# Routed results of a mixture-of-experts layer scattered by token choice instead of gathered by place

**Profile.** The page is one execution under the profiler, slowest core; times in us unless marked ns, Lnnn a source line. Parts: engine busy times, 40 slices in busy tenths (PEclk is TensorE's granted clock), DMA queues, the critical chain, the costliest instruction groups (busy, mean ns, idle before and its releaser), DMA issues. The chain is left out here.

```text
span 1057.1 us, 16471 instructions
## 1 busy us (share of the span) xinstructions
PE 781.7 (74%) x5202; PEld 718.6 (68%) x5203; DVE 557.7 (53%) x1438; ACT 395.8 (37%) x1005; POOL 312.1 (30%) x417
## 2 busy tenths in 40 slices
PE   4768768988785368798698698796277669999900
PEld 2657767978774327798697698795266669999800
DVE  6447587786774443616625735534554544444423
ACT  4214666776776024113113114101244434444400
POOL 7103466474557134012112102000274000000075
PEclk9656988989898558767777687685588989999955
DMA  5682563545400400001000000001555411111163
GB/s 180 220 171 92 132 158 83 122 141 146 88 18 16 145 5 11 1 1 47 1 1 30 17 1 16 16 1 31 167 183 167 141 50 56 56 52 56 45 198 104
DMA packets 58443, 83.59 MB, mean 79 GB/s; under 512 B 10904, under 2 KB 48100, under 8 KB 58384
## 3 DMA queue, kind: packets, MB, share of 16 engines
q1 hardware_dynamic: 53632, 71.72, 24.5%
q0 software_dynamic: 4032, 10.23, 3.1%
q10 hardware_dynamic: 720, 0.89, 0.3%
HBM read 47.95 MB, written 34.67 MB: 78 GB/s over the span
## 5 line engine op out<-in xcount | busy, mean ns | idle before, releaser
L2400 POOL DMA_INDIRECT c_YK<-sc_expert_out,c_pos x32 | 33.3, 1041 | 206.9 <-PEq L2383 197.4
L1539 POOL TENSOR_TENSOR b_GLO<-b_G,b_GHI 128x256 fp32r<-128x256 f32 x48 | 35.0, 733 | 184.2 <-ACT b_GHI L1611 184.1
L475 POOL TENSOR_TENSOR a_PL<-a_PF,a_PH 98x240 fp32r<-98x240 f32 x96 | 59.4, 640 | 87.9 <-ACT a_PH L609 61.8
L179 PE MATMUL PS<-c_WG,c_XH 128*128 (+1 forms) x224 | 82.1, 367 | 4.3 <-DVE c_XS L2190 3.1
L2321 PE MATMUL PS<-c_WD,c_HH 128*128 (+1 forms) x336 | 68.4, 282 | 20.5 <-DVE c_HL L2195 20.5
L2321 PEld LDWEIGHTS PS<-c_WD,c_HH 128*128 128x128 f32 x336 | 58.1, 201 | 23.0 <-DVE c_HL L2195 22.2
L2202 DVE TENSOR_TENSOR c_H<-PS,c_SG 128x384 f32<-128x384 f32 x56 | 31.0, 555 | 80.9 <-PE PS L179 80.3
L734 DVE TENSOR_TENSOR a_PL<-a_PF,a_PH 98x784 fp32r<-98x784 f32 x48 | 54.9, 1143 | 9.9 <-ACT a_PH L609 9.7
L179 PE MATMUL PS<-c_WG,c_XS 128*128 (+1 forms) x224 | 59.5, 347 | 0.0
L1611 ACT ACTIVATE b_G<-PS,b_b 128x256 f32<-128x256 f32 x48 | 23.9, 498 | 88.6 <-PE PS L179 88.6
L2153 ACT ACTIVATE c_Y<-PS 128x192 f32<-128x192 f32 x56 | 18.5, 331 | 93.2 <-PE PS L2321 93.2
(11 more groups left out here) (348 smaller groups left out, 2562.8 us busy)
## 6 DMA issues: line engine op xcount, KB each, us to landing
c_rawg<-in_c_gu SPq DMA_DIRECT2D x9, 768.0 KB, 4.3
a_QA<-sc_rel SPq DMA_DIRECT2D x16, 336.0 KB
c_XT<-sc_sorted SPq DMA_DIRECT2D x56, 96.0 KB, 2.0
sc_expert_out<-c_Y SPq DMA_DIRECT2D x56, 96.0 KB, 1.6
a_QA<-sc_qk SPq DMA_DIRECT2D x16, 288.0 KB
a_KA<-sc_qk SPq DMA_DIRECT2D x16, 288.0 KB
sc_sorted<-z_zeros POOLq DMA_DIRECT2D x4, 960.0 KB, 9.6
sc_qk<-a_QKH SPq DMA_DIRECT2D x4, 768.0 KB, 3.8
```

Of the source, the lines that this page charges most:

```text
L179: ins = nc.tensor.matmul(out, a, b, start=(n == 0), stop=(n == len(terms) - 1 and not more))
L475: ins = pool.tensor_tensor(PL[0:rows, s % 2, cols], PF[0:rows, s % 2, cols], PH[0:rows, s % 2, cols].bitcast(F32), ALU.subtract)
L1539: pool.tensor_tensor(GLO[:, m, tokens(u)], G[:, k % 4, :], GHI[:, m, tokens(u)].bitcast(F32), ALU.subtract)\
L2400: pool.indirect_dma_start(YK[k][:, t, :], None, YSd, bass.IndirectOffsetOnAxis(ap=pos[:, t, k:k + 1], axis=0))\
```

**Starting point.**

| what | value |
|---|---|
| median of 3 runs | 1058.67 us (1057.15 to 1063.89) |
| profiled execution, its own time | 1058.88 us |
| its span | 1057.1 us |
| TensorE matmul busy | 781.7 us (74%) |
| VectorE busy | 557.7 us (53%) |
| ScalarE busy | 395.8 us (37%) |
| GpSimd busy | 312.1 us (30%) |
| mean granted clock of TensorE | 0.794 |

**Reference program.**

```python
def _L1_ffn_ref(x, Wg_s, Wu_s, Wd_s, Wg_r, Wu_r, Wd_r, W_router, expert_bias):
    xf = x.reshape(-1, D)                       # 2048 x 192
    g_s = silu(einsum('td,edf->etf', xf, Wg_s))
    u_s = einsum('td,edf->etf', xf, Wu_s)
    shared_out = einsum('etf,efd->td', g_s * u_s, Wd_s)
    logits = xf @ W_router + expert_bias
    top_vals, top_idx = jax.lax.top_k(logits, 2)
    rw = softmax(top_vals, axis=-1)
    combine = zeros((T, E)).at[arange(T)[:, None], top_idx].set(rw)
    g_r = silu(einsum('td,edf->etf', xf, Wg_r))
    u_r = einsum('td,edf->etf', xf, Wu_r)
    out_e = einsum('etf,efd->etd', g_r * u_r, Wd_r)
    routed_out = einsum('etd,te->td', out_e, combine)
    return shared_out + routed_out
...
t = t + _L1_ffn_ref(_ln_t(t), ...)
```

**Patch.** The places of each token's two choices are turned round into a map from sorted row to choice: 32 small indirect DMAs write the choice numbers into `choice_of_row` (first filled with rows that no token uses), and the map is loaded into `ids`. In the routed steps GpSimd, no longer SyncE, takes each result out of `Y` by an indirect DMA to the row of its choice in `routed_out`, and releases the buffers of a step when both have landed. The residual and the shared results are loaded by SyncE at the start of the routed steps, and GpSimd adds them in four parts. The last block loads the routed results with eight plain DMAs.

```diff
@@ -1978,7 +1978,7 @@
 FT = FF // P
 
-def experts(nc, ctx0, PS, T, X3d, LGd, XSd, YSd, out, zeroed):
+def experts(nc, ctx0, PS, T, X3d, LGd, XSd, YSd, YRd, MAPd, out, zeroed):
 
     with ExitStack() as kept:
@@ -1998,6 +1998,15 @@
         pos = sb("pos", [P, NTT, NCH], I32)
         wts = sb("wts", [P, 3, NTT])
+        X3 = sb("X3", [P, NTT, C])
+        SH = sb("SH", [P, NTT, C])
+        HN = X3
+        NQ = 4
+        TQ = NTT // NQ
+        x3_in, sh_in, sums, ended = sem("residual_in"), sem("shared_in"), sem("sums_ok"), sem("sums_out")
+        residual_ok = sem("residual_plus_shared")
+        placed = [sem(f"results_placed{s}") for s in range(2)]
+        mapped, ids_in, places_ok = sem("choices_by_place"), sem("choices_of_rows"), sem("map_places_ok")
         chain = Chain(ctx0, nc, "c_dve_chain")
         scattered, pos_ok, wts_ok = sem("tokens_sorted"), sem("places_ok"), sem("weights_of_choices")
         with ExitStack() as stack:
@@ -2020,7 +2029,10 @@
             cmp = sb("cmp", [P, NRT, E])
             emf = sb("emf", [P, NRT])
             emap = sb("emap", [P, NRT], I32)
-            HN = sb("HN", [P, NTT, C])
+            choice = sb("choice", [P, NTT, NCH], I32)
+            ids = sb("ids", [P, NRT], I32)
+            place = lgt[:, :, 0:NCH].bitcast(I32)
+            tile_i, tile_f, scaled = (eq[:, :, n * NCH:(n + 1) * NCH] for n in range(3))
             WG = sb("WG", [P, 4, (E + 1) * 2 * FF], F32R)
             WD = sb("WD", [P, 2, FT, (E + 1) * C], F32R)
             rawg = sb("rawg", [P, 2, 2 * FF])
@@ -2044,7 +2056,7 @@
                 sig(n, 2) for n in ("t_ps", "x_hi", "x_lo", "gate_ps", "up_ps", "silu_ok", "h_ok", "ht_ps", "h_hi", "h_lo", "down_ps", "y_ok"))
             x_in = [sig(f"x_in{s}", 16) for s in range(2)]
             y_out = [sig(f"y_out{s}", 16) for s in range(2)]
-            NLOAD = 3
+            NLOAD = 4
             SHARED, STEPS = NTT // 2, (NTT + NRT) // 2
@@ -2060,6 +2072,7 @@
                     sp.dma_start(ident[:, :], T["ident"]).then_inc(loaded, 16)
                     sp.dma_start(tri[:, :, :], T["c_tri"]).then_inc(loaded, 16)
                     sp.dma_start(iota[:, :], T["c_iota"]).then_inc(loaded, 16)
+                    sp.dma_start(choice[:, :, :].bitcast(F32), T["c_choice"]).then_inc(loaded, 16)
                     sp.dma_start(rawg[:, :, :], T["c_gu"][E]).then_inc(w_in, 16)
                     sp.dma_start(rawd[:, :, :], T["c_d"][E]).then_inc(w_in, 16)
@@ -2097,11 +2110,13 @@
                     store_tiles(SHARED - 2)
                     load_tiles(SHARED + 1)
                     store_tiles(SHARED - 1)
+
+                    sp.dma_start(X3[:, :, :], X3d.rearrange("(t p) c -> p t c", p=P)).then_inc(x3_in, 16)
+                    for s in range(2):
+                        y_out[s].wait_abs(sp, 16 * SHARED)
+                    sp.dma_start(SH[:, :, :], YSd.rearrange("(t p) c -> p t c", p=P)).then_inc(sh_in, 16)
                     with sp.Fori(SHARED, STEPS - 2) as it:
                         load_tiles(it + 2)
-                        store_tiles(it)
-                    for it in range(STEPS - 2, STEPS):
-                        store_tiles(it)
                     for s in range(2):
                         y_out[s].wait_abs(sp, 16 * STEPS)
@@ -2109,13 +2124,39 @@
                 def _(pool):
                     pool.memset(WG[C2:P, 3, :].bitcast(F32), 0.0).then_inc(padded, 1)
-                    pool.wait_ge(zeroed, 16 * ZERO_DMAS)
+                    pool.wait_ge(zeroed, 16 * CLEARED)
                     pool.wait_ge(hn_in, 16)
                     pool.wait_ge(pos_ok, 1)
                     for t in range(NTT):
                         for k in range(NCH):
                             pool.indirect_dma_start(XSd, bass.IndirectOffsetOnAxis(ap=pos[:, t, k:k + 1], axis=0), HN[:, t, :], None)\
                                 .then_inc(scattered, 16)
+
+                    pool.wait_ge(places_ok, 1)
+                    pool.wait_ge(loaded, 16 * NLOAD)
+                    for t in range(NTT):
+                        for k in range(NCH):
+                            pool.indirect_dma_start(MAPd, bass.IndirectOffsetOnAxis(ap=place[:, t, k:k + 1], axis=0), choice[:, t, k:k + 1], None)\
+                                .then_inc(mapped, 16)
+                    pool.wait_ge(mapped, 16 * NCH * NTT)
+                    pool.dma_start(ids[:, :], MAPd.rearrange("(p t) c -> p (t c)", p=P)).then_inc(ids_in, 16)
+                    pool.wait_ge(ids_in, 16)
+
+                    for it in range(SHARED, STEPS):
+                        for s in range(2):
+                            n = 2 * (it - SHARED) + s
+                            y_ok.wait(pool, it, s + 1)
+                            pool.indirect_dma_start(YRd, bass.IndirectOffsetOnAxis(ap=ids[:, n:n + 1], axis=0), Y[:, s, :], None)\
+                                .then_inc(placed[s], 16)
+                        q = (it - SHARED - 6) // 2
+                        if 0 <= q < NQ and (it - SHARED) % 2 == 0:
+                            pool.wait_ge(x3_in, 16)
+                            pool.wait_ge(sh_in, 16)
+                            part = slice(q * TQ, (q + 1) * TQ)
+                            pool.tensor_tensor(SH[:, part, :], X3[:, part, :], SH[:, part, :], ALU.add).then_inc(residual_ok, 1)
+                        for s in range(2):
+                            pool.wait_ge(placed[s], 16 * (it - SHARED + 1))
+                            pool.sem_inc(y_out[s].sem, 16)
                 @block.scalar
                 def _(act):
@@ -2258,6 +2299,11 @@
                     chain(dve, dve.tensor_reduce(emf[:, :], cmp[:, :, :], AX.X, ALU.add))
                     dve.tensor_scalar(emap[:, :], emf[:, :], float(E - 1), None, ALU.min).then_inc(emap_ok, 1)
+                    chain(dve, dve.tensor_scalar(tile_i.bitcast(I32), pos[:, :, :], P.bit_length() - 1, None, ALU.arith_shift_right))
+                    dve.tensor_scalar(scaled, posf[:, :, :].rearrange("p k t -> p t k"), float(NRT), float(-NTT), ALU.mult, ALU.add)
+                    chain(dve, dve.tensor_copy(tile_f, tile_i.bitcast(I32)))
+                    dve.scalar_tensor_tensor(place, tile_f, float(1 - P * NRT), scaled, ALU.mult, ALU.add).then_inc(places_ok, 1)
+
                     dve.wait_ge(exped, 1)
                     chain(dve, dve.tensor_scalar(wts[:, 2, :], wts[:, 1, :], 1.0, None, ALU.add))
                     chain(dve, dve.reciprocal(wts[:, 0, :], wts[:, 2, :]))
@@ -2373,41 +2419,29 @@
 
         stack = kept
-        X3 = sb("X3", [P, NTT, C])
-        SH = sb("SH", [P, NTT, C])
         YK = [sb(f"YK{k}", [P, NTT, C]) for k in range(NCH)]
-        x3_in, sh_in, sums, ended = sem("residual_in"), sem("shared_in"), sem("sums_ok"), sem("sums_out")
-        NQ = 4
-        TQ = NTT // NQ
         gathered = [sem(f"results_in{q}") for q in range(NQ)]
         with nc.Block() as block:
             @block.sync
             def _(sp):
-                sp.dma_start(X3[:, :, :], X3d.rearrange("(t p) c -> p t c", p=P)).then_inc(x3_in, 16)
-                sp.dma_start(SH[:, :, :], YSd[0:NTT * P, :].rearrange("(t p) c -> p t c", p=P)).then_inc(sh_in, 16)
+                for q in range(NQ):
+                    for k in range(NCH):
+                        first_row = k * NTT * P + q * TQ * P
+                        sp.dma_start(YK[k][:, q * TQ:(q + 1) * TQ, :],
+                                     YRd[first_row:first_row + TQ * P, :].rearrange("(t p) c -> p t c", p=P)).then_inc(gathered[q], 16)
                 for q in range(NQ):
                     sp.wait_ge(sums, TQ * (q + 1))
                     sp.dma_start(out.rearrange("(t p) c -> p t c", p=P)[:, q * TQ:(q + 1) * TQ, :],
                                  X3[:, q * TQ:(q + 1) * TQ, :]).then_inc(ended, 16)
                 sp.wait_ge(ended, 16 * NQ)
-            @block.gpsimd
-            def _(pool):
-                pool.wait_ge(pos_ok, 1)
-                for t in range(NTT):
-                    for k in range(NCH):
-                        pool.indirect_dma_start(YK[k][:, t, :], None, YSd, bass.IndirectOffsetOnAxis(ap=pos[:, t, k:k + 1], axis=0))\
-                            .then_inc(gathered[t // TQ], 16)
-
             @block.vector
             def _(dve):
-                dve.wait_ge(x3_in, 16)
-                dve.wait_ge(sh_in, 16)
                 dve.wait_ge(wts_ok, 1)
-                chain(dve, dve.tensor_tensor(SH[:, :, :], X3[:, :, :], SH[:, :, :], ALU.add))
+                dve.wait_ge(residual_ok, NQ)
                 for q in range(NQ):
-                    dve.wait_ge(gathered[q], 16 * NCH * TQ)
+                    dve.wait_ge(gathered[q], 16 * NCH)
                     for t in range(q * TQ, (q + 1) * TQ):
                         ins = dve.scalar_tensor_tensor(SH[:, t, :], YK[0][:, t, :], wts[:, 0, t:t + 1], SH[:, t, :], ALU.mult, ALU.add)
                     chain(dve, ins)
@@ -2422,15 +2456,18 @@
```

(21 more changed lines are left out.)

**Effect.** Change in run time: -1.1%.

| kernel | median | runs | ratio to before, 95% interval |
|---|---|---|---|
| changed, first measurement | 1051.1 us (1041.56 to 1057.56) | 4, before 1061.28 us | 0.9894 [0.9849, 0.9938] |
| changed, measured again | 1048.19 us (1041.52 to 1059.23) | 10, before 1055.67 us | 0.9935 [0.9895, 0.9975] |

The change made the kernel 0.7 to 1.1% faster, 7 to 11 us by the two ratios, where about 25 us were forecast and the range ended at 1048.

A forecast was written before the change was run, and what follows sets the result against it. TensorE was taken to pace the routed steps at 7.2 us each, GpSimd's 32 gathers to bound the 51 us last block. Sum: 1058.7 - 32 + 5 + 1.7, about 1033.5 us, range 1024 to 1048.

The forecast's parts named there:

- The end without gathers: Last block: without GpSimd's 32 gathers the tail is 12 + 2.8 + 3.1 + 1.5, about 19 us instead of 51, 32 us saved.
- The hand-over to the last block: Between routed steps and last block: the last scatter lands about 1.5 us later than the plain store did.
- The stall for the tokens of the third routed step: Third routed step's tokens queue behind 3.1 MB of loads taking 10 to 12 us; TensorE stalls once, about 5 us.
- The routed steps keep their pace: Routed steps: the second scatter frees buffers near 894.8, next write at 895.70; 0.9 us left, no stall expected.
- The map, forecast 1 to 2 us of contention: Before routed steps: 32 small scatters, 40 us, end some 10 us before first routed result; traffic beside weight loads costs 1 to 2 us.

**Why the prediction was wrong in size.**

The forecast of a faster kernel was right, and 25 us of gain was more than twice what was measured (7 to 11 us). The main cause: of the 31 us gained in the last block, two costs took 20 back. GpSimd's drain of 8.6 us, which ran hidden before and now stands between the steps and the last block, was not foreseen; a stall of TensorE for token loads behind 3.1 MB was priced at 5 us and cost 11. That is 15 us more than the forecast had for them, and takes its 25 us to about 10.

- **The end without gathers, forecast 32 us saved.** The step said that 3.1 MB of plain loads, the last quarter's sums and the last store take about 19 us instead of 51. In the changed kernel 19.8 us pass from the first of these loads to the end. With GpSimd's drain left out, the last result leaves PSUM 23.1 us before the end, against 53.9 us in the kernel before: 30.8 us saved. The size was right, though not the limit, so the agreement is in part luck. The loads were taken to set the pace, with 12 us, and one quarter of sums to follow; instead the first quarter is in after 5.7 us and VectorE then works without a pause on four quarters of 2.8 us each, 16.8 us in place of 14.8.
- **The hand-over to the last block: the term that was missing.** The prediction gave it 1.5 us for the scatter's later landing, and that part was about right: without the drain the first load of the last block is issued 4.0 us after the last result, against 2.8 us in the kernel before. It did not ask what GpSimd does at the end of a block. There it drains for 8.64 us, and all engines wait. In the kernel before it had issued its last scatter by 809 us, and this drain ran beside the steps; now GpSimd works up to the last result. With the block closed without that drain the kernel took 1040.68 us, 7.5 us less than the changed one on the same chip, and the stretch from the last result to the end fell from 32.3 to 23.1 us.
- **The stall for the tokens of the third routed step, forecast 5 us, measured 11.** The wait was as predicted: 3.1 MB of residual and shared results go ahead of a token tile in SyncE's queue, and the tile lands 10.3 us after issue instead of 2.0. The Trainium skill, "DMA: Bandwidth & Descriptors", section "Queues, rings and completion order", states that each DMA engine consumes a ring's descriptors in order; the trace agrees: the tile landed at about 870.8 us, 0.1 us after the shared results issued ahead of it. The large loads were put at 10 to 12 us and took 13, so TensorE waited 6.9 us, not 5. The step took 18.4 us in place of 7.2, and the other 4.3 us had no term in the prediction: once TensorE had idled, its granted clock was 0.53 in the next 10 us, which made its matmuls of this step 3.2 us longer, and it idled for 1.3 us once more after the tile had come. With the same loads issued in four parts behind the token loads, the step took 7.19 us and the kernel 1040.43 us, 7.8 us less than the changed one.
- **The routed steps keep their pace: right.** No stall was expected from GpSimd's freeing a result's buffer later: the margin had been put at 0.9 us and a scatter's landing at about 3 us. It is 2.3 us after the issue, and the steps took 7.2 us, those with an addition on GpSimd too.
- **The map, forecast 1 to 2 us of contention: not settled.** Building it ended before the first routed result, as forecast: its last DMA, the load of the map, was issued 16 us ahead of that result. Without the 32 small scatters the kernel took 1039.41 us on another chip, ratio 0.9851 [0.9783, 0.9919], but the shared steps were not clearly shorter in any profile. The map's 32 DMAs do make the drain 2.6 us longer (8.64 us with them, 6.02 without).

From the changed kernel's profile: 30.8 us saved at the end, less 9 us for the drain and the hand-over with it, less 11 us in one step, leaves about 11 us. The medians say 7 to 10, inside the spread that the untouched stages bring: they took 766 to 783 us in seven profiles. With both costs removed, and the computation unchanged, the kernel took 1032.0 us, ratio 0.9766 [0.9699, 0.9832]. That this lies at the forecast's 1033.5 us is in part luck: the forecast has 5 us of stall in it, which this kernel has not, and without them it says 1028.5.

**What to carry to other kernels.**

When work moves to an engine that used to finish early, look also at what that engine does after its last instruction: a drain or a barrier that ran hidden is on the path once the engine is the last to arrive. A large load that nobody needs yet does not belong ahead of a small one that is needed next on the same queue; cut it and put the pieces behind. And price a stall of TensorE with what follows it: here 6.9 us of waiting cost 11.2, of which 3.2 were the lower clock after it.

**What was not expected of the hardware.**

GpSimd's drain has a duration that follows what GpSimd issued, also when nothing is in flight any more. All scatters had landed at its start, yet it took 8637 ns in every profile of the kernels with the map, and 6023 ns in both without the map's 32 indirect DMAs. The difference is 82 ns for each DMA less, and 8637 ns over the 105 that GpSimd issues in this layer (32 tokens, 32 map entries, one load, 40 results) is also 82 ns. Other drains of the same profiles fit this. In the changed kernel the drain of the last block, before which GpSimd issues nothing new, takes 40 ns:

```profile
L2424 POOLq DRAIN  x1: 40/40/40, 1021.1 to 1021.1; - x1
```

And in the first attention block, where GpSimd issues four DMAs in the kernel before and five in the others (the fill of the map), its drain takes 3157 ns in the one profile with four and 3237 to 3242 ns in the seven with five. That one more DMA costs the same 80 ns, though it moves 20 KB where a map scatter moves 512 bytes, speaks for the number of DMAs and not for their bytes. That drain also began before an addition of 1.8 us on GpSimd had ended, so the count alone does not give a drain's length.

In the kernel before, two drains took 19.2 and 18.4 us. They began while GpSimd was still issuing its 32 indirect DMAs, ended 2.7 and 3.0 us after GpSimd's part in the last of these (32 times 82 ns are 2.6 us), and both were hidden. The four counts and these two rows are what is known; why the drain grows with the number was not tried.
